# A fused decoder block on one core: weight splits and a normalisation rearranged in iteration 14, and the rows of the self attention shared anew among three queues

## The edit

In the self attention, TensorE projects the first half as soon as the second fp16 part of the first transposed tile is there, and no longer waits for both tiles. The 12 issues of query rows and 3 issues of key rows are shared out anew: ScalarE's queue loses one query row and the low key row, SyncE's queue gives up one key row and takes the query row, GpSimd's queue takes two key rows ahead of its first context split. Self round 4 goes ahead of the maximum row of rounds 0 to 3. In and around iteration 14, GpSimd splits weight units 8 and 9 earlier, does four units (10 to 13) ahead of the reciprocal deviation, then waits until VectorE has written the normalised tiles before it splits unit 14, and leaves unit 15 until after the maxima are sent and the selection matrix is built. VectorE normalises in step 2 in place of step 1.

```diff
@@ block.sync @@
-            for row in (0, 2):
-                sp.dma_start(ks[2][row::4, :, 0:T], k12[:, 0, 0:T]).then_inc(kself_in[0], 16)
+            sp.dma_start(ks[2][0::4, :, 0:T], k12[:, 0, 0:T]).then_inc(kself_in[0], 16)
+            sp.wait_ge(q2_ok, 2)
+            query_rows(sp, 0, 0, 2, 1, qs_ok[0], (3,))
@@ block.gpsimd @@
             query_rows(pool, 0, 0, 1, 0, qs_ok[1])
+            pool.wait_ge(kself1_ok, 2)
+            pool.wait_ge(kself2_ok, 2)
+            pool.wait_ge(kfill_ok, 1)
+            for row, part in ((1, 1), (2, 0)):
+                pool.dma_start(ks[2][row::4, :, 0:T], k12[:, part, 0:T]).then_inc(kself_in[1], 16)
             split_first(0)
...
                     for u in range(NW * (i - B + 5), NW * (i - B + 6)):
                         split_unit(u)
+            for u in range(2 * NW, 2 * NW + 2):
+                split_unit(u)
             memset(ones_h[:], 1.0)
...
             send_maxima(B - 3)
-            for u in range(2 * NW, 3 * NW + 1):
+            for u in range(2 * NW + 2, 3 * NW + 2):
                 split_unit(u)
             rstd_of(2, 0)
-            for u in range(3 * NW + 1, 4 * NW):
-                split_unit(u)
+            pool.wait_ge(xn_ok, 2 * TT + TILES[0][1])
+            split_unit(3 * NW + 2)
             send_maxima(B - 2)
             memset(pairsel[:], 0.0).then_inc(pairsel_step, 1)
...
-            split_unit(NP)
+            for u in range(3 * NW + 3, UNITS):
+                split_unit(u)
@@ block.tensor @@
             pe.wait_ge(wt2_ok, 2)
-            pe.wait_ge(xt2_ok, 2)
             pe.wait_ge(b_loaded, 5 * 16)
             for half in range(2):
+                pe.wait_ge(xt2_ok, half + 1)
                 project(SELF_W, half, 4 + half, q_psum)
...
-            for n in range(3):
-                pe.wait_ge(qs_ok[n], HG * 16)
-            pe.wait_ge(kself_in[0], 2 * 16)
-            pe.wait_ge(kself_in[1], 16)
+            for n, sent in enumerate((HG + 1, HG, HG - 1)):
+                pe.wait_ge(qs_ok[n], sent * 16)
+            pe.wait_ge(kself_in[0], 16)
+            pe.wait_ge(kself_in[1], 2 * 16)
             for m in range(8):
                 self_round(m)
-                if m == 3:
+                if m == 4:
                     self_max_rows(0)
@@ block.scalar @@
-            query_rows(act, 0, 0, 2, 1, qs_ok[2])
-            act.wait_ge(kself2_ok, 2)
-            act.wait_ge(kfill_ok, 1)
-            act.dma_start(ks[2][1::4, :, 0:T], k12[:, 1, 0:T]).then_inc(kself_in[1], 16)
+            query_rows(act, 0, 0, 2, 1, qs_ok[2], (0, 1, 2))
@@ block.vector @@
-                    if i == B - 2 and d == 1:
+                    if i == B - 2 and d == 2:
                         norm_apply(2, 0)
```

More of the change, by code:

```diff
@@ L622, in split_keys @@
                     else:
-                        pool.wait_ge(kself_in[0], 2 * 16)
-                        pool.wait_ge(kself_in[1], 16)
+                        pool.wait_ge(kself_in[0], 16)
+                        pool.wait_ge(kself_in[1], 2 * 16)
                 nc.gpsimd.tensor_tensor(k12[:, 0, cols], k32[:, cols],
```

## The program it belongs to

```python
def reference(x, ctx_1024, fside_BxS2_0, ...):        # x 16x56x128, ctx 16x1500x128, bias 16x1500
    x = x + attn(layernorm(x), qkv_w, qkv_b, proj_w, proj_b)      # 16 heads of 8, softmax, no mask
    x = x + xattn(layernorm(x), ctx, bias, Wq, Wk, Wv, Wo)        # scores / sqrt(8) + bias, softmax
    x = x + ffn(layernorm(x), Wg, W1, W2, W3, Ws1, Ws2, Ws3)      # top 4 of 32 experts, width 64,
    return x                                                      # capacity 448, plus one shared expert
```

## Baseline

| what | value |
|---|---|
| median of 3 runs | 479.01 us (478.52 to 479.05) |
| the profiled execution, time | 479.18 us |
| its span | 477.4 us |
| TensorE busy / VectorE / ScalarE / GpSimd | 89% / 73% / 67% / 62% |
| mean granted TensorE clock | 0.942 |
| chain that ended last, shares | PE 72%, DVE 11%, ACT 5%, POOL 5%, DMA 3%, issue 2% |

### Profiler output for the unedited kernel

How to read it: one execution, slowest core, us unless ns; L and a number is a source line. 1 busy time by engine, 2 the same in 40 slices (tenths; PEclk the granted TensorE clock), 3 DMA queues, 4 the chain that set the end, 5 groups by cost and what they waited for, 6 DMA issues and landing times.

```text
span 477.4 us, 16298 instructions
## 1 busy us (share of the span) xinstructions
PE 423.2 (89%) x6928; PEld 292.1 (61%) x6928; DVE 348.6 (73%) x544; ACT 319.3 (67%) x675; POOL 297.9 (62%) x249
## 2 busy tenths in 40 slices
PE   3338968798999999999999999999989699989996
PEld 2125747265676776766766767767766486555674
DVE  7364537987778877778877778777778744869796
ACT  6415622466887788888788887878877497464563
POOL 7789467989686685685685765857837461544100
PEclk9856986699999999999999999999999799999999
DMA  6477338556858867568559489295343000000000
GB/s 156 148 134 137 113 86 224 128 151 135 193 155 131 182 155 140 163 143 172 149 107 209 133 121 172 103 114 157 123 96 85 2 2 3 1 0 1 25 1 18
DMA packets 78120, 53.30 MB, mean 112 GB/s; under 512 B 62968, under 2 KB 69216, under 8 KB 78048
## 3 DMA queue, kind: packets, MB, share of 16 engines
q1 hardware_dynamic: 76136, 50.88, 48.0%
q0 software_dynamic: 1248, 0.85, 0.7%
q10 hardware_dynamic: 664, 0.52, 0.4%
HBM read 17.05 MB, written 0.46 MB: 37 GB/s over the span
## 4 chain that ended last, share of the span: by engine, by line
PE 72%; DVE 11%; ACT 5%; POOL 5%; DMA 3%; issue 2%; ACTq 1%; SPq 1%; DVEq 0%; POOLq 0%
PE ps L1042 18%; PE ps L867 13%; PE ps L1018 6%; PE ps L375 4%; PE ps L377 4%; PE ps L376 4%; PE ps L870 4%; DVE mx L1625 3%; PE ps L1166 3%; PE ps L795 2%; PE ps L798 2%; PE ps L796 2%; DVE mself L1485 2%; PE ps L877 2%; PE ps L900 2%
## 5 line engine op out<-in xcount | busy, mean ns | idle before, releaser
L1625 DVE TENSOR_REDUCE mx<-ps 120x2 f32<-120x1000 f32 x192 | 221.1, 1195 | 58.4 <-PE ps L1018 58.4
L1319 ACT ACTIVATE p<-ps 125x448 f32<-125x448 f32 x288 | 141.6, 549 | 19.3 <-PE ps L1042 15.7
L1042 PE MATMUL ps<-qall,ks 128*125 128x224 f16 x768 | 127.8, 272 | 5.9 <-DMA qall<-mrow 1.9
L1042 PEld LDWEIGHTS ps<-qall,ks 128*125 128x125 f16 x768 | 76.7, 137 | 44.0 <-issue 19.1
L625 POOL TENSOR_TENSOR k<-k,zero 128x500 f16<-128x500 f32 x48 | 49.8, 1037 | 66.7 <-ACT k L1245 52.2
L867 PE MATMUL ps<-p,v 125*27 125x168 f32 x1152 | 65.3, 312 | 0.1
L629 POOL TENSOR_TENSOR k<-k 128x500 f16<-128x500 f32 x48 | 54.4, 1134 | 3.8
L1319 ACT ACTIVATE wnat<-ps 125x448 f32<-125x448 f32 x96 | 47.1, 542 | 9.8 <-PE ps L1042 9.8
L611 POOL TENSOR_TENSOR ch<-ctx,ch 128x1536 f16<-128x1536 f32 x16 | 49.8, 3110 | 1.5 <-DMA ct<-ch 0.3
L1018 PE MATMUL ps<-ks,qall 31*56 31x500 f16 x768 | 43.7, 404 | 3.9 <-DVE mx L1625 3.3
L601 POOL TENSOR_TENSOR ch<-ctx,zero 128x1536 f16<-128x1536 f32 x16 | 44.0, 2748 | 2.5 <-issue 2.4
(11 more groups left out here) (198 smaller groups left out, 771.7 us busy)
## 6 DMA issues: line engine op xcount, KB each, us to landing
ks<-k SPq DMA_DIRECT2D x48, 375.0 KB
ctx<-in_ctx SPq DMA_DIRECT2D x16, 672.0 KB
ctx<-in_L_ffn_W SPq DMA_DIRECT2D x48, 64.0 KB, 2.2
ks<-brow SPq DMA_DIRECT2D x32, 46.9 KB
ctx<-in_ctx SPq DMA_DIRECT2D x16, 78.0 KB
ct<-ch SPq DMA_TRANSPOSE x32, 6.3
qall<-q POOLq DMA_DIRECT2D x12, 42.0 KB, 3.2
xs<-in_x SPq DMA_DIRECT2D x1, 448.0 KB, 4.0
```

The costliest lines, as they stand in the source:

```text
L1042: last = mm(stb[score_bank(r, c, s, half)][0:KP, 224 * (g % 2):224 * (g % 2) + 224], ks[c % 3][:, g, KP * s:KP * s + KP], qall[:, g, :, 3 ...
L1319: A(p[s % 4][0:KP, 448 * half:448 * half + 448], stb[score_bank(r, c, s, half)][0:KP, 0:448], ACT.Exp, scale=SCALE).then_inc(exp_done, 1)
L1625: V.tensor_reduce(mx[:, h:h + 2, k // 2], mxb[0:120, 2 * pair:2 * pair + 2, 0:CH], axis=AX.X, op=ALU.max).then_inc(mx_read, 1)
```

## On the chip

Faster: a run takes 1.1% less time than it did.

The changed kernel took 473.4 us, median of 6 runs (472.12 to 476.4); the kernel before, measured beside it, took 478.95 us (478.2 to 479.25). The ratio is 0.9894, with an interval from 0.9862 to 0.9926: about 5.1 us less by the ratio, 5.6 us by the medians. The runs of the changed kernel lie 4.3 us apart, those of the kernel before 1.05 us in this comparison and 4.05 us in a later one with 23 runs (median 477.9 us). The profiled execution of the changed kernel is its slowest run: 476.4 us, span 474.5 us, mean granted clock 0.946.

What follows compares the result with a forecast made beforehand. It took a chain of waits through successive engines before the loop, and nearly full VectorE in iteration 14, as the bounds. 0.7 + 0.9 + 3.0 = 4.6 us, 4.2 kept: 474.8 us, range 473.0 to 477.3.

Steps and rivals of the forecast that it cites:

- The step on iteration 14: Iteration 14: VectorE's four normalisations cost 1.1 us, not 3.43 (2.3 us less); last maxima no longer behind them, 0.7 more: 3.0 us.
- The 0.4 us kept back for the routing: Iteration 14 onward: of the 4.6 us sum only 4.2 us was kept, since later splits fall beside VectorE's routing work.
- The other side that was named: GpSimd's key rows take 2 us each to issue, delaying entry; units 15 and 16 cancel iteration 14's gain: 480.5 us; slower 0.06.
- The step that failed: Self attention: rounds start 0.7 us earlier, round 4 gives 0.9 us; what leaves the chain of waits moves everything behind.
- The first piece: Self attention entry: TensorE starts the rounds 0.7 us earlier, including about 0.55 us of its standstill before the first projection.
- Round 4: Self attention: round 4 ahead of the maximum row removes most of VectorE's 0.98 us of idle time: 0.9 us.

## Afterwards

### Why the prediction was right, and in which steps it was off

The forecast was 474.8 us, from 1.6 us in the self attention and 3.0 us in iteration 14, less 0.4 us for later collisions. Measured were 473.4 us against 478.95 us, a ratio of 0.9894 (0.9862 to 0.9926). That the total came out is partly luck: of the 1.6 us in the self attention nothing can be seen in the times, and the clock, which the sum didn't have, gave 1.4 us in iteration 14.

**The main cause is iteration 14.** With that part alone the kernel took 473.57 us against 477.9 us, ratio 0.9921 (0.9898 to 0.9943), 3.8 us less. In the profiles, the stretch from ScalarE's first read of the output bank in iteration 14 to its last after iteration 15 fell from 33.66 to 29.96 us with it (29.97 us with the whole change). What did it is that VectorE's four normalisations no longer run beside GpSimd's weight splits. With the new order kept and the splits put back beside them, they took 3.33 us in place of 1.12, TensorE's clock dropped to 1.2 GHz after its wait for them, and the stretch was 32.99 us: 3.0 us of the 3.7 were gone. The 0.7 us that stayed belong to the order and to VectorE's small operations that scale the attention heads into `tok`, which no split slowed there either (0.54 us in place of 1.12). No run keeps the old order and takes the splits away, so what the order is worth by itself stays open.

One line of the diff gives most of this: with only VectorE's normalisations moved from step 1 to step 2, the kernel took 475.11 us (ratio 0.9935, 0.9910 to 0.9960) and the stretch 30.31 us, because GpSimd was just finishing its last split when they began. GpSimd's regrouped units add 0.35 us in the stretch; in the times, their share isn't clear of the noise.

The whole change shows 5.1 us by the ratio and the iteration 14 part alone 3.8 us, but the two medians are 473.4 and 473.57 us and the intervals overlap. Where the other 1.3 us would come from, or whether they are there, no run shows.

**The step on iteration 14** said: 2.3 us less for the normalisations, 0.7 us since the last maxima stand no longer behind them. Its sum was right, its two terms were not. The last maxima release TensorE 3.93 us sooner (12.23 us after the stretch begins before, 8.30 us after): 3.35 us for the normalisations that stood ahead and 0.58 us for the small operations on `tok`, which took 1.12 us beside the splits and 0.54 us without. TensorE then waits 0.94 us for the normalised tiles, which are now the later ones. That makes 2.99 us, against a forecast of 3.0.

**A term that the sum lacked** is the clock. Before, TensorE stood 2.92 and 0.93 us in this iteration, its granted clock fell to 1.2 GHz, and the work from the release by the maxima to the next step's values took 4.46 us; after, at 2.4 GHz throughout, it took 4.02 us with the wait of 0.94 us in it, so 3.08 us. The difference, 1.38 us, came on top. Where the clock fell elsewhere, it cost about as much: about 1.5 us with the splits put back, and about 1.5 us behind each of two long waits before iteration 1. The forecast costed a wait by its own length, and left out what follows it.

**The 0.4 us kept back for the routing** were the right worry, mis-sized: units 15 and 16 now both run beside VectorE's routing operations, and from VectorE's reduction at 384.71 us (388.38 us before) to the start of the last operation on `tok` it takes 3.90 us in place of 3.22. Unit 15 runs where unit 16 ran before, beside operations of the same length as then; the cost is unit 16's. GpSimd splits unit 16 in the changed kernel while VectorE works on `tok`; VectorE's operation takes 0.75 us, and the cast ahead of it 0.35 in place of 0.18 us. In the kernel before, unit 16 was split from 388.63 to 390.46 us, and the operation, at 391.43 us, took 0.25 us. First the changed kernel, GpSimd and then VectorE; last VectorE of the kernel before:

```profile
386.75 0.83 POOL L690 TENSOR_TENSOR k<-ctx,zero 128x384 f16<-128x384 f32 x1
387.66 0.92 POOL L693 TENSOR_TENSOR k<-ctx,k 128x384 f16<-128x384 f32 x1
```

```profile
387.26 0.35 DVE L1587 CAST ctx<-ctx 128x32 f32<-128x32 uint32 x1
387.65 0.24 DVE L1505 RECIPROCAL rec<-heads 56x16 f32<-56x16 f32 x1
387.93 0.75 DVE L1508 TENSOR_TENSOR tok<-heads,rec 56x96 f32<-56x96 f32 x1
```

```profile
390.93 0.18 DVE L1581 CAST ctx<-ctx 128x32 f32<-128x32 uint32 x1
391.15 0.24 DVE L1499 RECIPROCAL rec<-heads 56x16 f32<-56x16 f32 x1
391.43 0.25 DVE L1502 TENSOR_TENSOR tok<-heads,rec 56x96 f32<-56x96 f32 x1
```

That gives back 0.68 us, where 0.4 us was kept: 2.99 + 1.38 - 0.68 = 3.69 us, the measured difference of the stretches.

The other side that was named, 480.5 us, needed key rows that take GpSimd 2 us each to issue and splits that give all back; the two rows took 1.14 us together, and the splits gave back 0.68 us.

The lengths tell how the two engines collide. Four normalisations beside the splits took 3.43 us, 0.86 us each, as long as a split operation (0.83 to 0.92 us); alone they take 0.28 us each. The split operations took the same 0.82 to 0.91 us beside them. VectorE's maxima out of PSUM took 2.29 to 2.31 us for two with and without splits beside them. The Trainium skill, "SBUF — State Buffer", section "Who interferes with whom", says that VectorE and GpSimd share a pair of ports, that with VectorE in a two-port mode, which `tensor_scalar` can enter, the engine that issues first holds the pair for a whole instruction while the other waits, that a VectorE operation with two SBUF inputs contends with a GpSimd operation that reads SBUF, and that `tensor_reduce` never contends on this chip. This case's traces agree in the lengths just given (the normalisations are `tensor_scalar`, the operation on `tok` has two SBUF inputs, the maxima are `tensor_reduce`); in which mode the normalisations ran, no view shows.

**The step that failed is the self attention.** It said that the rounds begin 0.7 us earlier, that round 4 ahead of the maximum row gives 0.9 us, and that what leaves the chain of waits there moves everything behind. The first piece came to 0.77 us in the profile of the changed kernel (23.62 against 24.39 us), though the row that lands last is now another. But that profile also ran its first three projections 0.19 us apart, and the one before 0.33 to 0.37 us apart; a profile without the part has the 0.19 us too, so it isn't the change's doing. Like compared with like, the part gives 0.3 us here: 23.62 against 23.95 us where the projections began fast, 24.14 against 24.46 us in the mean of three profiles each where they began slowly. The first projection itself began 0.42 us earlier (12.56 against 12.98 us), where about 0.55 was forecast. Round 4 gave 0.42 us (the last reduction ends at 32.88 against 34.07 us, less the 0.77): VectorE's idle time moved one round on, since round 5 still waits until ScalarE has read the maximum row (0.45 us on TensorE, 0.56 us on VectorE). Together that is half of the 1.6 us: the four profiles with the part start the first pair at 36.15 to 36.80 us, the four without at 36.97 to 37.66 us, 0.8 us apart in the mean.

The rest failed on the way. With this part alone the kernel took 478.04 us against 477.9 us (ratio 0.9997, 0.9972 to 1.0022), an interval that excludes 1.6 us. The profile of the changed kernel was 1.26 us ahead of the one before at the first pair and still 1.32 us ahead at 110 us, and 0.93 us behind at 123 us. Between lies a wait of TensorE for a row of maxima before iteration 1, which GpSimd sends late, behind twelve query rows, a context split and key splits. How long it is follows the landing of that small transfer (3.2 to 5.2 us), with the part and without it, and behind the longer waits (2.7 and 3.4 us) the clock fell: the same work took 8.98 us without the wait and 10.38 to 13.83 us with it. That moved executions by more than the part was worth: with the row sent early, the changed kernel took 471.13 us with all runs within 0.8 us. Whether the part then gives its 0.3 to 0.7 us, as single profiles have it, stays open.

### What to carry to other kernels

Before moving work between engines, look for elementwise operations that take several times what the same shape takes elsewhere in the trace: putting one engine's SBUF work at another time, here by one line on VectorE, can be worth more than making it less. Price a standstill of TensorE with the clock that may follow it, and a gain early in the program only after the next wait that another engine's queue ends. If runs of one kernel lie several us apart, find the wait where they part, and compare stretches behind it.

### What was not expected of the hardware

- GpSimd's issue of a key row (128 partition rows) took 0.57 us, the same as one of its query rows (0.60 us for 32 rows), where 1 us was estimated.
- A standstill of 2.7 us was followed by the low clock and one of 1.9 us was not, but the length doesn't decide it alone: with the splits put back beside the normalisations, the clock from 366 to 370 us was 0.72 though TensorE was busy 3.13 and 3.57 us of the two stretches of 4 us up to there, with waits of under 0.5 us each. And with only the normalisations moved, waits of 1.44 and 0.94 us in iteration 14 left it at 1.00.
- The length of a wait before iteration 1 was set by the landing of a transfer of 1.8 KB, the row of maxima. It took 3.2 to 5.2 us from issue to landing, in five profiles, in which the context transposes were issued around it.
